# A four-layer graph network: the front squares the transposed features in four pieces, loads no features by rows, and asks for the constants later

### What is the reference?

```python
x = _layernorm(x + _L0_gnn_ref(x, L0_gnn_weight, src, dst, edge_type_32, ...), axis=-1)

def _L0_gnn_ref(feat, weight, src, dst, etypes, E_per_rel):
    gathered = feat[src]
    seg = dst * R + etypes
    per_node_rel = segment_sum(gathered, seg, num_segments=N * R).reshape(N, R, D_in)
    return einsum('nri,rio->no', per_node_rel, weight)
...
x = _layernorm(x + _L1_gnn_ref(x, edge_index, L1_gnn_Ws, L1_gnn_bs, ...), axis=-1)
x = _layernorm(x + _L2_gnn_ref(x, edge_index, edge_weight1, ...), axis=-1)
x = _layernorm(x + _L3_gnn_ref(x, edge_index, L3_gnn_weight, L3_gnn_bias), axis=-1)
```

### What was edited?

The load of x by rows is gone. The transposed features are loaded in four pieces of 13, 12, 12 and 12 blocks, each into both halves of the partitions, with a semaphore for each piece. ScalarE squares each piece as it lands, over all 128 partitions, with a sum of its own; the tensor engine adds the five columns over the partitions, and VectorE adds the four of x. As every feature is there twice, the sum for x, and with it its scale, is taken over two copies. ScalarE's wait for the constants, with the two absolute values, moves from before unit 0 to unit 21; the sum of them on the tensor engine moves from unit 23 to 35, and VectorE's `bound` from 22 to 34.

```diff
-        squares, scale, unscale = sb("squares", [P, 2]), sb("scale", [P, 2]), sb("unscale", [P, 1])
+        squares, roots = sb("squares", [P, 1 + len(pieces)]), sb("roots", [P, 2])
+        scale, unscale = sb("scale", [P, 2]), sb("unscale", [P, 1])
...
-            sp.dma_start(x_rows.rearrange("p (b d) -> p b d", d=D), a["x"].rearrange("(b p) d -> p b d", p=P)).then_inc(x_landed, 16)
-            for rows in (slice(0, D), slice(D, P)):
-                sp.dma_start(xf[rows, :], a["xT"]).then_inc(xT_landed, 16)
+            for k, (lo, hi) in enumerate(pieces):
+                for rows in (slice(0, D), slice(D, P)):
+                    sp.dma_start(xf[rows, lo * P:hi * P], a["xT"][:, lo * P:hi * P]).then_inc(xT_landed[k], 16)
...
-            pe.wait_ge(squared, 2)
+            pe.wait_ge(squared, 1 + len(pieces))
             pe.wait_ge(ones_made, 1)
-            nc.tensor.matmul(m.ps[:, 7, 0:2], ones_d[:], squares[:], start=True, stop=True).then_inc(spread, 1)
+            nc.tensor.matmul(m.ps[:, 7, 0:1 + len(pieces)], ones_d[:], squares[:], start=True, stop=True).then_inc(spread, 1)
...
-                if u == 23:
+                if u == 35:
                     pe.wait_ge(sized, 2)
...
-            act.wait_ge(x_landed, 16)
-            act.activation(x_parts[:, 0:NB * D], x_rows, ACT.Square, accum_out=squares[:, 1:2]).then_inc(squared, 1)
-            act.wait_ge(rooted, 1)
-            act.activation(squares[:], scale[:], ACT.Sqrt).then_inc(rooted, 1)
+            for k, (lo, hi) in enumerate(pieces):
+                act.wait_ge(xT_landed[k], 32)
+                act.activation(x_parts[:, lo * P:hi * P], xf[:, lo * P:hi * P], ACT.Square,
+                               accum_out=squares[:, 1 + k:2 + k]).then_inc(squared, 1)
+            act.wait_ge(rooted, 2)
+            act.activation(roots[:], scale[:], ACT.Sqrt).then_inc(rooted, 1)
             act.wait_ge(scaled, 1)
             act.activation(w_parts[:, 0, :], wf, ACT.Copy, scale=scale[:, 0:1]).then_inc(w_high, 1)
-            act.wait_ge(xT_landed, 32)
             high(0)
-            act.wait_ge(loaded, total)
-            act.activation(size_w, m.w1[:], ACT.Abs).then_inc(sized, 1)
-            act.activation(size_b, m.b1[:], ACT.Abs).then_inc(sized, 1)
             for u in range(units):
+                if u == 21:
+                    act.wait_ge(loaded, total)
+                    act.activation(size_w, m.w1[:], ACT.Abs).then_inc(sized, 1)
+                    act.activation(size_b, m.b1[:], ACT.Abs).then_inc(sized, 1)
...
-                dve.tensor_scalar(scale[:], m.ps[:, 7, 0:2], 1e-30, None, ALU.max).then_inc(rooted, 1)
-                dve.wait_ge(rooted, 2)
-                then_next(dve.reciprocal(scale[:], squares[:]))
+                dve.tensor_scalar(scale[:, 0:1], m.ps[:, 7, 0:1], 1e-30, None, ALU.max).then_inc(rooted, 1)
+                then_next(dve.tensor_reduce(scale[:, 1:2], m.ps[:, 7, 1:1 + len(pieces)], axis=AX.X, op=ALU.add))
+                dve.wait_ge(step, at)
+                dve.tensor_scalar(scale[:, 1:2], scale[:, 1:2], 1e-30, None, ALU.max).then_inc(rooted, 1)
+                dve.wait_ge(rooted, 3)
+                then_next(dve.reciprocal(scale[:], roots[:]))
...
-            chores = {22: bound, 5: lambda: low(1), 11: lambda: low(2), 17: lambda: low(3), 20: localize, 23: relate, 26: gates,
+            chores = {34: bound, 5: lambda: low(1), 11: lambda: low(2), 17: lambda: low(3), 20: localize, 23: relate, 26: gates,
...
-                if u in chores and u == 22:
+                if u in chores and u == 34:
```

More of the change, by code:

```diff
@@ L244, in front @@
     x_parts = m.x_parts
-    x_rows = m.h.rearrange("p b d -> p (b d)")
     at = 2 * R * D
@@ L274, in front @@
         wide, wide_late = sb("wide", [P, PG]), sb("wide_late", [P, NB - 1])
-        supers_landed, w_landed, x_landed, xT_landed = sem("supers_landed"), sem("w_landed"), sem("x_landed"), sem("xT_landed")
+        supers_landed, w_landed = sem("supers_landed"), sem("w_landed")
+        xT_landed = [sem(f"xT_landed{k}") for k in range(len(pieces))]
         edges_landed, loaded = sem("edges_landed"), m.loaded
@@ L558, in _ @@
                     dve.tensor_scalar(y[:, u % ring, :], sums_of(u), unscale[:], None, ALU.mult).then_inc(dve_copied, 1)
-                if u in chores and u != 22:
+                if u in chores and u != 34:
                     chores[u]()
```

### What did one profiled run look like?

One profiled execution on the slowest core, in us unless ns is written; L12 is line 12 of the kernel. 1 busy time (PEld: TensorE's weight loads), 2 busy tenths in 40 slices (PEclk: granted clock), 3 DMA queues, 4 the chain that ended last, 5 costly groups with the idle time before them and its releaser, 6 DMA issues. The chain is left out here.

```text
span 5089.5 us, 107318 instructions
## 1 busy us (share of the span) xinstructions
PE 3682.9 (72%) x21821; PEld 2569.2 (50%) x21821; DVE 3170.9 (62%) x8127; ACT 2502.4 (49%) x6755; POOL 3094.3 (61%) x3284
## 2 busy tenths in 40 slices
PE   4666666666666666649996677877777777777785
PEld 1333333333333333335555566666666666666664
DVE  4777777777777777741113566666666666666666
ACT  4566666666666666631101344444444444454443
POOL 3377777777777777720000577766767667676672
PEclk9755555555555555559997899989999999999998
DMA  9511111111111111136771444434334343343442
GB/s 326 204 52 26 52 52 52 33 46 52 52 52 26 52 52 52 26 137 260 283 288 50 122 116 112 123 105 124 110 109 123 107 124 110 108 123 107 124 112 70
DMA packets 420542, 541.04 MB, mean 106 GB/s; under 512 B 91660, under 2 KB 353548, under 8 KB 407484
## 3 DMA queue, kind: packets, MB, share of 16 engines
q1 hardware_dynamic: 314988, 374.70, 21.9%
q0 software_dynamic: 105168, 162.77, 12.8%
HBM read 438.34 MB, written 98.81 MB: 106 GB/s over the span
## 5 line engine op out<-in xcount | busy, mean ns | idle before, releaser
L1492 POOL DMA_INDIRECT store<-p_table,store x1612 | 1521.1, 944 | 1278.0 <-ACT store L1411 803.4
L676 POOL DMA_INDIRECT store<-rel_table,store x1612 | 1520.9, 943 | 553.4 <-issue 490.9
L700 PE MATMUL ps<-store 128*65 128x128 f32 x3224 | 1052.3, 438 | 485.0 <-DMA store<-rel_table,store 335.2
L700 PEld LDWEIGHTS ps<-store 128*65 128x65 f32 x3224 | 498.8, 213 | 851.8 <-DVE arena L750 594.7
L1543 PE MATMUL ps<-store,ident 128*128 128x128 f32 x3224 | 708.4, 303 | 272.7 <-DVE store L1635 260.2
L1643 DVE TENSOR_TENSOR arena<-arena,ps 128x128 f32 x1612 | 463.0, 287 | 703.4 <-PE ps L1553 506.9
L1423 ACT ACTIVATE store<-ps 128x128 f32<-128x128 f32 x1612 | 448.9, 278 | 755.1 <-PE ps L1546 720.4
L640 ACT CAST arena<-ps 128x392 fp8e4<-128x392 f32 x784 | 800.2, 1021 | 0.0
L750 DVE TENSOR_TENSOR arena<-arena,ps 65x128 f32 x1612 | 451.4, 280 | 539.6 <-PE ps L700 412.4
L638 ACT ACTIVATE arena<-ps,less 128x392 bf16<-128x392 f32 x784 | 460.3, 587 | 632.8 <-PE ps L691 608.8
L1543 PEld LDWEIGHTS ps<-store,ident 128*128 128x128 f32 x3224 | 508.5, 198 | 418.0 <-issue 241.5
(11 more groups left out here) (210 smaller groups left out, 3421.7 us busy)
## 6 DMA issues: line engine op xcount, KB each, us to landing
arena<-counts SPq DMA_DIRECT2D x36, 3136.0 KB, 10.2
arena<-q_table SPq DMA_DIRECT2D x1612, 64.0 KB
rel_table<-arena SPq DMA_DIRECT2D x49, 1024.0 KB, 5.9
counts<-arena SPq DMA_DIRECT2D x12, 3136.0 KB
arena<-counts SPq DMA_DIRECT2D x24, 1536.0 KB
store<-rel_table,store POOLq DMA_INDIRECT x1612
store<-p_table,store POOLq DMA_INDIRECT x1612
arena<-in_xT SPq DMA_DIRECT2D x2, 1568.0 KB, 20.1
```

The lines of the kernel that those rows point to most:

```text
L676: pool.indirect_dma_start(feat[:, u, 0:D], None, table, bass.IndirectOffsetOnAxis(ap=stage[:, u:u + 1], axis=0)).then_inc(landed[u], 16)
L700: nc.tensor.matmul(m.ps[0:D + 1, u % 3, 0:P], feat[:, u, :], onehot[:, u, :], start=True, stop=True).then_inc(summed, 1)
L1492: pool.indirect_dma_start(feat[:, u, :], None, p_table, bass.IndirectOffsetOnAxis(ap=stage[:, u:u + 1], axis=0)).then_inc(landed[u], 16)
```

### How fast was the old version?

| | before |
|---|---|
| median of 3 runs | 5092.95 us (5092.88 to 5093.65) |
| profiled execution, its own time | 5093.63 us |
| its span in the trace | 5089.5 us |
| mean granted TensorE clock | 0.755 of full speed |
| busy share: PE, VectorE, GpSimd, ScalarE | 72%, 62%, 61%, 49% |
| first product in the front | 36.65 us |
| first table store issued | 50.58 us |
| first instruction of ScalarE in the first pass | 190.90 us |

### Did it help?

Change in run time: -0.27%.

The changed kernel takes 5081.52 us (median of 13 runs, 5074.86 to 5087.07), the kernel before 5093.29 us (13 runs, 5089.07 to 5099.69): the ratio is 0.9973, with a 95% interval of 0.9965 to 0.9981, that is 10 to 18 us of 5093. The medians differ by 11.8 us. The forecast was 5082.8 us, in a range of 5079 to 5086.5.

A forecast was written before the change was run, and what follows sets the result against it. Loads and waits bound the front until the first store, DMA engines afterwards. The first store 10.4 us sooner, less perhaps 0.5 us for gathers, gave about 10 us net: 5082.8 us, range 5079 to 5086.5.

The forecast's parts named there:

- What bounds the front: First 190 us: loads and waits set the pace until the first store at 50.58 us, then DMA engines at about 419 GB/s.
- The transposed features (xT) in place near 24 to 25 us: Loads before the first store: without x, w and xT (4.25 MB) end there at 200 GB/s, against 32.8 us.
- The case that the forecast named for a slower kernel: Quarter-length rows load at half rate (xT near 40 us), joined chores stall stores 5 us more: about 5098 us; chance 0.04.
- The tensor engine about 1 us sooner: Front: scales now wait for xT's last piece, so the first product comes at 35.7 us, against 36.65.
- the chain from the last square to the scales: Front, after xT's last piece is squared: terms of 0.2 and 2.9 us in the sum to the first product.
- The first store near 40.2 us: Start of table stores: products at 35.8, four slow ones per unit (1.7 us), two 1.1 us copies; 10.4 us gained from 50.58.
- The larger gain is ScalarE's wait for the constants: Before ScalarE's first copy: the wait held it until 47.9 + 0.5 us, though products were ready from about 38.5 us.
- The dip moves at equal cost: Store stream: VectorE's late chores move from unit 22 to 34, and the dip to 252 and 321 GB/s moves along, costing the same.
- Gathers take back perhaps 0.5 us: Early store stream: GpSimd's gathers now meet the stores and cost perhaps 0.5 us, leaving about 10 us net.

### Why was the prediction right, and which of its steps were not?

**The main cause.** The kernel is 11.8 us faster by the medians (5081.52 against 5093.29) because the stream of table stores starts 10.85 us sooner (39.73 against 50.58 us), and all that follows moves with it. The largest single reason is that the 1.6 MB load of x by rows left the one queue that all loads share ahead of that stream: with this load alone put back, the first pass over the edges started at 188.34 instead of 179.52 us, so 8.8 of the 11.4 us gained there were gone. About 1.2 us of that come from a wait which that kernel needs for the load, so the load itself costs about 7.7 us, an estimate from these two numbers. The gain needs the other parts too. With the squares taken only after all pieces had landed, 4.8 us were gone; with the wait for the constants and the bound (a small reduction on VectorE that the tensor engine waits for) at their old places, 4.15 us. These losses overlap and don't add up to 11.4, since each undoes a part of one chain.

**What bounds the front: right in the main.** The forecast held that a chain of loads and waits bounds the front until the first store, and the DMA engines bound it afterwards, so that only the start of the stream can move. The stream took 140.32 us before and 139.79 after. But its length can move too: with the bound alone at its old place in the changed kernel it took 142.74 us.

**The transposed features (xT) in place near 24 to 25 us: right.** The last of them were used from 24.71 us on. The case that the forecast named for a slower kernel, shorter rows loading at half the rate, didn't arise. The estimate took 200 GB/s for all loads ahead of the edges, and the slices of the changed kernel from 2.5 to 22.5 us show 202 to 236 GB/s (219 in the mean), with 383 to 398 GB/s for the edges. The Trainium skill, SBUF — State Buffer, in the section on the DMA port swizzle, says that partitions 0 to 63 reach only 8 of the 16 DMA ports of SBUF, with about 218 GB/s as the limit. The trace agrees in the mean, 219 GB/s, though single slices lie up to 236: the matrices (w) and xT go to 64 partitions at a time, the edges to all 128. x by rows went to all 128 partitions, but in pieces of 256 bytes, and the slices that it filled before showed no more, 218 and 217 GB/s. The Trainium skill, DMA: Bandwidth & Descriptors, in the section on small descriptors, names a fixed overhead for each packet as one of two reasons why such pieces are slow. The trace agrees with the low rate; it doesn't show the overhead by itself.

**The tensor engine about 1 us sooner: right.** It was 1.5 us (35.15 against 36.65). The scales now wait for the last of the features, and that gives back most of what the loads gained: 8.1 us sooner with xT, 1.5 us sooner with the first product. The term of the sum that was most off is the chain from the last square to the scales: 3.1 us in the forecast, 2.3 us measured (26.31 to 28.63).

**The first store near 40.2 us: right.** It came at 39.73. The first product was 0.6 us sooner than in the sum, and the second unit's copy followed the first after 1.5 us (37.05 and 38.53) instead of 1.7.

**"The larger gain is ScalarE's wait for the constants": wrong as an attribution.** In the kernel before, this wait did end at 47.89 us, some 9 us after the first products were there to be copied. But the wait was long because the queue was. With only the wait and the bound moved in the kernel before, the first pass came only 5.5 us sooner: the store was then issued behind the last constant, at 44.56 us, and its data lay behind theirs. With the load of x gone and the wait kept, the constants were there at 39.19 instead of 47.89 us, the first store went at 41.90, and 7.2 of the 11.4 us were there. In the changed kernel the place of the wait itself is worth perhaps 1.6 us, which two single executions hardly resolve: 183.67 us with wait and bound undone, 182.08 with the bound alone undone. The forecast noticed that the constants would land near 39.6 us, but drew from it only that they don't hold the store, and not that most of the wait had already gone with the load.

**"The dip moves at equal cost": wrong.** With the bound alone put back to unit 22, the first pass came 2.56 us later (182.08 against 179.52). At unit 22 the bound stands right behind an index chore of VectorE, the localizing of the edges (2.4 us, from 73.48 to 75.92 in the kernel before); the tensor engine waited 3.4 to 4.0 us for it. After the wait of 3.4 us its granted clock was 0.50, the lower of its two levels (1.2 and 2.4 GHz), for about 2 us, and the stores fell to 269 and 213 GB/s. At unit 34 nothing stands ahead of it, the wait was 1.5 us, and the clock stayed at 1.00; the next chore, right behind it, made the tensor engine wait 2.2 us at the price of two slices of 342 and 372 GB/s. How large the gain is depends on when the stream starts: with the early start the stream took 2.95 us less with the bound at unit 34 (139.79 against 142.74), with the late start only 1.0 us less (139.32 with the load of x back, against 140.32 in the kernel before), which the spread of single executions doesn't resolve.

**"Gathers take back perhaps 0.5 us": not refuted, and not shown.** The forecast expected GpSimd's gathers of first entries, which now run beside the first stores, to cost 0.5 us. With the bound at unit 34 in both, the stream took 139.79 us when it started at 39.73 us, and 139.32 us when the load of x held it back to 49.02 us, where these gathers had all but ended: 0.5 us, as forecast. With the bound at unit 22 in both, the early start cost 2.4 us (142.74 against 140.32). From 40 to 52.5 us the rates were 347 to 413 GB/s in the changed kernel. That it is the gathers was not tried alone; that the products arrive one by one, where before two blocks were waiting, may be part of it.

**Where luck comes in.** The total came out within 1.3 us of the median partly because errors met. The start of the stores moved 10.85 us where the forecast had 10.4, and the stream became 0.5 us shorter where it was to become 0.5 us longer: the forecast had no gain from the place of the bound, and that gain covered what the early start cost.

### What carries over to other kernels?

When all inputs come through one queue, a load that another layout of the same data can replace costs its full transfer time on everything behind it, even if its own consumer never waits long: here 1.6 MB delayed the last of the features by 8.3 us. A long wait for the last of many small loads says first that the queue ahead of it is long; moving the wait gains only down to the next thing that stands behind the same queue. Short index work on an engine that also empties PSUM should not be joined with a step that the tensor engine waits for: moving the bound away from the localizing was worth 2.6 us, in one execution of each kernel. The wait of 3.4 us cost more than its length, as the granted clock stood at 0.50 behind it.

### What did the runs show of the hardware?

Loads to alternating halves of the partitions, in pieces of about 0.4 MB, ran no slower than one half after the other in whole: slices of 202 to 236 GB/s with the pieces, mostly 161 to 250 GB/s before, and 14.8 us against 16.2 us from the landing of the load ahead to that of the last feature. Asking for both halves in turn didn't bring them to the 383 to 398 GB/s of 128 partitions. The Trainium skill, DMA: Bandwidth & Descriptors, says in its rules for kernel authors that two transfers to disjoint halves serialize, and the trace agrees.

In the changed kernel one wait on a semaphore stands between ScalarE's last square and its root, and the load of the root's table starts 0.02 us behind the square (26.31 us). With the load of x back there are two waits, and the table load starts 1.18 us behind it, when the second wait has ended (35.72 us): there it was no longer hidden, and the 1.28 us of the load fell into the chain.

The same message pass took 2161 to 2168 us in seven kernels that don't differ there. That spread of 7 us is more than half of the whole gain of 11.8 us.
